# Sharing one power call between two norms ahead of a state-space layer, normalising rows on two engines, and putting two projections ahead of the step-size products

## The chip, the cores and the metric

The kernel runs on one core of a Trainium2 chip. The metric is the device time of one launch in microseconds (us). The five engines are TensorE (PE in the profile, with its weight loads as PEld), VectorE (DVE), ScalarE (ACT), GpSimd (POOL) and SyncE (SP, which here only issues DMAs). Each engine goes through its own list of instructions in order; semaphores tie the lists together.

## What is computed

The input x has 2 sequences of 1024 tokens with 128 features. Four layers follow each other, each of the form "x plus layer(layernorm(x))": attention with 16 heads, a mixture of 8 experts, a state-space layer, and the same mixture of experts again. The change lies in the third. Cut to what it touches:

```python
x = x + L_ssm(layernorm(x))            # layernorm: (x - mean) / sqrt(var + eps)

def L_ssm(x):
    res = x
    u = x * rsqrt(mean(x * x) + eps) * norm_w      # a second norm, over the same 128 features
    z, xBC, dt = split(u @ in_proj_w.T, [256, 256 + 512])   # gate, convolution input, 4 step sizes
    xBC = silu(conv(xBC) + conv_b)                 # 4 taps along the sequence, per channel
    dt = softplus(dt + dt_bias)
    ...                                            # scan in chunks, times silu(z), norm
    return res + y @ out_proj_w.T
```

A row that has been through the layernorm has mean zero and mean square var / (var + eps), so the second norm's factor can be had from the variance: it is one over the square root of that value plus eps.

## The kernel before

The 2048 tokens lie in SBUF as 16 tiles of 128 tokens (partition: token in tile; free: features). `x` is the running sum, `xn` its normalised form, `meanvar` mean and variance by tile. The tiles are handled in two halves `b` of eight tiles (one sequence each). The order of the work on every engine is written out by hand, and so are the semaphores. `link` on DVE makes the next instruction wait for the one before.

The entry of the state-space layer, which is `state_space(k)` on each engine with k = 2:

- DVE adds the expert outputs that come back from DRAM (`add_experts`, L905), then takes statistics of a half (L721, L724) and writes variance plus eps into `rstd` (L727).
- GpSimd raises it to the power -1/2 (`rsqrt`, L572), half by half. DVE then makes the second norm's argument in `rms` (L969 to L971, three small products per half), and GpSimd raises that to -1/2 as well. So there are four power calls, each over 8 columns.
- DVE normalises all sixteen tiles into `xn` (L974). ScalarE multiplies them by `rms` into `un` (L1215, a Copy with a per-row scale), in halves. GpSimd adds `xn` to `x` (L667), which is the residual.
- TensorE transposes `un` in four groups of four tiles (`transpose_tiles`, L1306); ScalarE copies each group into `xnT` (`transposed`, L1094).
- TensorE multiplies all four groups by the step-size weights (L1560); ScalarE copies the product (L1219); after two projections TensorE transposes it (L1576), and DVE makes softplus of it (`softplus`, L943 to L958), with one exponential on ScalarE (L1221) in the middle. The last product there is `log_decay`.
- `project(n)` (L1569) multiplies one 512-token part by 128 columns of the input weights. The first sixteen (`early`) come here: eight for the convolution, eight for the gate. ScalarE copies each out (`projected`, L1230, or L1232 with SiLU for a gate) and makes the first tap (`first_tap`, L1238); DVE adds the other three taps (`convolve`, L986); ScalarE applies SiLU with the bias (`activate`, L1244).
- Then come the chunks (from L1595 on TensorE), two sequences in turn, sixteen in all.

On DVE softplus stands ahead of all convolutions:

```python
link(dve.tensor_scalar(neg_a[:], neg_a[:], -1.0, None, ALU.mult))
softplus()
...
for u in range(CONV * BATCH):
    convolve(u)
```

Of the kernel before, what the change touches and what calls it, by code (L numbers as in the profile page):

```python
# [9 lines left out]
ALU = mybir.AluOpType  # L10
# [3 lines left out]
P = 128  # L14
# [53 lines left out]
def bass_hybrid(nc, t, out, stage=9):  # L68

    ctx = ExitStack()  # L70
    with ctx:
# [65 lines left out]
        rms = sb("rms", [P, TILES])  # L137
# [144 lines left out]
        m_w = sem("m_w")  # L282
        s_nega = sem("s_nega")
# [277 lines left out]
        def _(pool):  # L561
# [99 lines left out]
            def state_space(k):  # L661
                pool.memset(before_conv[:, :, :, 0:TAPS - 1], 0.0).then_inc(m_pad, 1)
                rsqrt(k, rstd)
                rsqrt(k + 1, rms)

                pool.wait_ge(m_xn, BATCH)
                pool.tensor_tensor(x[:], x[:], xn[:, :, 0:D], ALU.add).then_inc(m_res, 1)  # L667
# [38 lines left out]
            if stage >= 3:  # L706
                experts(1, 4)

        @block.vector
        def _(dve):  # L710
# [8 lines left out]
            def layernorm(b, k):  # L719
# [5 lines left out]
                link(ins)  # L725
                tl = slice(b * BT, (b + 1) * BT)
                dve.tensor_scalar(rstd[:, tl], meanvar[:, tl, 1], EPS, None, ALU.add).then_inc(s_ln, 1)  # L727
# [210 lines left out]
            def softplus():  # L938

                v, e, z, z2, p, q = (sp_tmp[:, i, :] for i in range(6))  # L940
                by_head = "p (t h) -> p t h"
# [4 lines left out]
                dve.scalar_tensor_tensor(q, v, -1.0, v, ALU.mult, ALU.min).then_inc(m_dt, 1)  # L946
                dve.wait_ge(m_de, 1)
# [13 lines left out]
            def state_space(k):  # L961
                for b in range(BATCH):
                    add_experts(0, [2 * b, 2 * b + 1])
                    layernorm(b, k)
                for b in range(BATCH):

                    tl = slice(b * BT, (b + 1) * BT)
                    dve.wait_ge(s_rstd, 2 * k + b + 1)
                    link(dve.tensor_tensor(rms[:, tl], meanvar[:, tl, 1], rstd[:, tl], ALU.mult))  # L969
                    link(dve.tensor_tensor(rms[:, tl], rms[:, tl], rstd[:, tl], ALU.mult))  # L970
                    dve.tensor_scalar(rms[:, tl], rms[:, tl], EPS, None, ALU.add).then_inc(s_ln, 1)  # L971
                for b in range(BATCH):
                    for i in range(b * BT, (b + 1) * BT):
                        ins = dve.tensor_scalar(xn[:, i, 0:D], x[:, i, :], meanvar[:, i, 0:1], rstd[:, i:i + 1],  # L974
                                                ALU.subtract, ALU.mult)
                    ins.then_inc(m_xn, 1)
                dve.wait_ge(s_nega, 1)
                link(dve.tensor_scalar(neg_a[:], neg_a[:], -1.0, None, ALU.mult))
                softplus()
# [12 lines left out]
                for u in range(CONV * BATCH):  # L992
                    convolve(u)

# [82 lines left out]
            if stage >= 3:  # L1077
                experts(1, 4)
# [5 lines left out]
        def _(act):  # L1084
# [111 lines left out]
            def state_space(kt):  # L1196
# [97 lines left out]
        def _(pe):  # L1294
# [250 lines left out]
            def state_space(kt):  # L1545
# [11 lines left out]
                pe.wait_ge(m_wc, 5)  # L1557
                for q in range(4):
                    pe.wait_ge(s_trc, 4 * kt + q + 1)
                    ins = pe.matmul(bank[4][q * QUAD:(q + 1) * QUAD, :], wdtT[:], xnT[:, q * HALF:(q + 1) * HALF],  # L1560
                                    start=True, stop=True)
                ins.then_inc(m_lt, 1)

# [7 lines left out]

                for n in range(2):
                    project(n)
                pe.wait_ge(m_lc, 1)
# [3 lines left out]
                for n in range(2, early):  # L1578
                    project(n)
# [137 lines left out]
```

## Time and profile before

| what | value |
|---|---|
| runs shown | 816.51, 820.06 and 820.30 us, median 820.06 |
| profiled execution, its own time | 812.7 us |
| its span from first to last instruction | 810.9 us |
| mean granted clock of TensorE | 0.929 of full |
| busy: PE, DVE, ACT, POOL | 681.9, 572.8, 409.4, 199.5 us |

The profile is of one execution, and every start time counts from the first instruction of that span. "Busy" is the time in which an engine had an instruction under way. Such a share is a mean over four layers with different limits, so it says little about a stretch of some 50 us; that is what the rows below are for. The chain of waits goes back from the last instruction, at each step to what released it.

### The profile page before, as it was taken

The numbers are of one execution on the slowest core, as the hardware profiler recorded it, in microseconds if no ns is written. First come the engines' busy times: TensorE is split into PE (matmuls) and PEld (weight loads), VectorE is DVE, ScalarE is ACT, GpSimd is POOL, SyncE is SP. The second block draws the span as 40 slices with busy tenths as digits, with TensorE's granted clock in tenths as the row PEclk, the third lists the DMA queues.
The fourth block names the chain that finished last, engine by engine and source line by source line (L and its number), as shares of the span: only waits on it lengthen the run. The fifth ranks groups of instructions, "written<-read, shape, count | busy, mean of one in ns | idle before, by whom it ended". The sixth has DMA issues, their size and how long they took to land.

```text
span 810.9 us, 11705 instructions
## 1 busy us (share of the span) xinstructions
PE 681.9 (84%) x4283; PEld 368.9 (45%) x4283; DVE 572.8 (71%) x1082; ACT 409.4 (50%) x792; POOL 199.5 (25%) x229
## 2 busy tenths in 40 slices
PE   5398999999999999999877879917678797788990
PEld 3243333333333433333223667803146696357780
DVE  3687888888888898888416953344868777696331
ACT  1134877877777787777863212106655431331210
POOL 4343200000000000000100442443134564145242
PEclk9695999999999999999998999967799999799996
DMA  4220232222233356520000122020000000011304
GB/s 120 47 32 1 39 64 50 48 49 49 50 52 53 53 81 78 65 28 9 2 0 1 37 63 79 27 68 1 0 0 1 1 2 1 0 34 51 94 27 120
DMA packets 42944, 31.99 MB, mean 39 GB/s; under 512 B 10428, under 2 KB 38120, under 8 KB 42888
## 3 DMA queue, kind: packets, MB, share of 16 engines
q1 hardware_dynamic: 38360, 25.53, 17.3%
q0 software_dynamic: 2368, 4.41, 1.7%
q10 hardware_dynamic: 2160, 1.31, 0.6%
q8 instruction: 34, 0.56, 0.3%
q14 instruction: 22, 0.18, 0.1%
HBM read 12.74 MB, written 9.86 MB: 28 GB/s over the span
## 4 chain that ended last, share of the span: by engine, by line
PE 51%; DVE 21%; issue 10%; POOL 7%; ACT 5%; DMA 4%; SPq 1%; ACTq 0%; POOLq 0%; DVEq 0%
PE obank L1381 14%; PE ebank L1367 9%; PE mbank L1344 7%; PE tbank L1367 5%; POOL y_dram L658 4%; DVE xbc L986 4%; DVE before L873 4%; DVE before L871 2%; ACT probs L1141 2%; PE mbank L1520 1%; DVE stats L721 1%; PE mbank L1391 1%; DVE xn L732 1%; PE mbank L1600 1%; DMA gathered<-y_dram 1%
## 5 line engine op out<-in xcount | busy, mean ns | idle before, releaser
L765 DVE TENSOR_REDUCE negmax<-mbank 128x2 f32<-128x1024 f32 x256 | 302.6, 1221 | 41.7 <-PE mbank L1344 41.2
L1141 ACT ACTIVATE probs<-ebank 128x512 f32<-128x512 f32 x336 | 188.0, 603 | 58.0 <-PE ebank L1367 36.7
L1367 PE MATMUL ebank<-qs,ks 64*128 64x512 f32 x336 | 136.4, 480 | 4.1 <-ACT probs L1141 3.2
L1381 PE MATMUL obank<-probs,values 128*32 128x512 f32 x1024 | 138.1, 612 | 0.0
L1344 PE MATMUL mbank<-ks,qs 33*128 33x512 f32 x512 | 116.0, 438 | 15.4 <-DMA ks<-halves 13.3
L1141 ACT ACTIVATE probs<-tbank 128x512 f32<-128x512 f32 x176 | 106.3, 604 | 13.0 <-PE ebank L1367 10.6
L1367 PEld LDWEIGHTS ebank<-qs,ks 64*128 64x128 f32 x336 | 53.9, 187 | 97.0 <-ACT probs L1141 72.0
L1367 PE MATMUL tbank<-qs,ks 64*128 64x512 f32 x176 | 83.7, 475 | 3.0 <-ACT probs L1141 2.0
L1344 PEld LDWEIGHTS mbank<-ks,qs 33*128 33x128 f32 x512 | 52.8, 191 | 34.7 <-issue 15.4
L1367 PEld LDWEIGHTS tbank<-qs,ks 64*128 64x128 f32 x176 | 33.0, 188 | 53.4 <-ACT probs L1141 49.4
L647 POOL DMA_INDIRECT sorted_dram<-xn,slot x32 | 39.0, 1219 | 68.9 <-DVE slot L858 61.6
L658 POOL DMA_INDIRECT y_dram<-y_sb,dest x42 | 39.4, 939 | 62.2 <-DVE y_sb L935 53.1
L623 POOL TENSOR_TENSOR x<-x,att 128x128 f32<-128x128 f32 x16 | 7.3, 459 | 187.2 <-DVE att L787 187.2
L1166 ACT ACTIVATE hidden<-mbank,b1T 128x320 f32<-128x320 f32 x28 | 14.8, 527 | 76.3 <-PE mbank L1520 76.3
L986 DVE SCALAR_TENSOR_TENSOR xbc<-before_conv,conv_w,xbc 128x512 f32<-128x512 f32 x48 | 42.0, 887 | 3.8 <-ACT xbc L1238 2.7
L873 DVE TENSOR_SCALAR before<-prow,r 128x512 bf16<-128x512 f32 x96 | 39.4, 482 | 0.0
L612 POOL TENSOR_TENSOR maxparts<-maxall,zeros 128x16 fp32r<-128x16 f32 x16 | 3.5, 221 | 142.5 <-DVE maxall L776 142.5
L1569 PE MATMUL mbank<-xnT,winT 128*128 128x512 f32 x48 | 29.7, 727 | 8.6 <-ACT before_conv L1230 6.4
L1520 PE MATMUL mbank<-sortedT,w 128*128 128x320 f32 x112 | 35.0, 461 | 0.0
L1381 PEld LDWEIGHTS obank<-probs,values 128*32 128x32 f32 x1024 | 20.2, 108 | 32.5 <-ACT probs L1141 22.1
L1462 PE MATMUL obank<-w,hidden 128*128 128x128 f32 x256 | 33.5, 281 | 1.8 <-DVE y_sb L928 1.8
L1487 PEld LDWEIGHTS mbank<-onehot,before 128*128 128x128 bf16 x512 | 21.4, 96 | 28.4 <-DVE before L873 10.9
(231 smaller groups left out, 968.7 us busy)
## 6 DMA issues: line engine op xcount, KB each, us to landing
w<-in_L_ffn_W_dram SPq DMA_DIRECT2D x16, 256.0 KB, 4.4
qs<-halves SPq DMA_DIRECT2D x62, 64.0 KB
ks<-halves SPq DMA_DIRECT2D x62, 64.0 KB
sorted_dram<-zeros SPq DMA_DIRECT2D x2, 1120.0 KB, 11.9
y_dram<-y_sb SPq DMA_DIRECT2D x8, 256.0 KB, 2.5
gathered<-y_dram SPq DMA_DIRECT2D x8, 256.0 KB, 3.8
sorted_x<-sorted_dram SPq DMA_DIRECT2D x14, 129.0 KB, 2.4
x<-in_L_attn_a_x_dram SPq DMA_DIRECT2D x2, 512.0 KB, 5.3
```

The source lines that it names most:

```text
L647: pool.indirect_dma_start(sorted_dram[f][:, :], bass.IndirectOffsetOnAxis(ap=slot[:, i:i + 1], axis=0), xn[:, i, :], None).then_inc(s_scat ...
L658: pool.indirect_dma_start(y_dram[f][:, :], bass.IndirectOffsetOnAxis(ap=dest[0:n, e, m:m + 1], axis=0), y_sb[0:n, yi % 2, m, :], None).the ...
L765: dve.tensor_reduce(negmax[:, p % 2, :, h, i], mbank[:, max_item(m) % 2, :].rearrange("p (u n) -> p u n", u=2), AX.X, ALU.max, negate=True ...
L873: ins = dve.tensor_scalar(before[:, n % RANK_RING, :], columns, pj, None, ALU.is_lt if g < j // 4 else ALU.is_le)
L986: ins = dve.scalar_tensor_tensor(conv_out(u), before_conv[:, c, b, h * HALF + w:h * HALF + w + HALF], conv_w[:, c, w:w + 1], conv_out(u), ...
L1141: act.activation(probs[:, s % PROB_RING, e % 2, e % 4 // 2 * HALF:(e % 4 // 2 + 1) * HALF], exp_bank[item % 3], ACT.Exp, scale=ATT_SCALE). ...
L1344: ins = pe.matmul(mbank[:, item % 2, u * HALF:(u + 1) * HALF], qs[k, slot, i * P:(i + 1) * P], ks[k, slot, h * HALF:(h + 1) * HALF], start ...
L1367: pe.matmul(exp_bank[item % 3], ks[k, slot, i * P:(i + 1) * P], qs[k, slot, h * HALF:(h + 1) * HALF], start=True, stop=True).then_inc(s_ef ...
L1381: ins = pe.matmul(bank[6][q:q + VCOLS, :], values_flat[:, v:v + VCOLS], probs[:, s % PROB_RING, u, h * HALF:(h + 1) * HALF], start=(i == 0 ...
L1462: ins = pe.matmul(bank[6][:, (i % 4) * D:(i % 4 + 1) * D], hidden[:, g % 2, c, (i % 4) * P:(i % 4 + 1) * P], w2[:, 0, c, :], start=(c == 0 ...
L1520: pe.matmul(bank[i][:, 0:CAP], w1[:, e, i * P:(i + 1) * P], sortedT[:, (e - 1) * CAP:e * CAP], start=True, stop=True).then_inc(s_h, 1)
L1569: pe.matmul(bank[n % 4] if n < early else bank[3], winT[:, c * P:(c + 1) * P], xnT[:, b * SEQ + h * HALF:b * SEQ + (h + 1) * HALF], start= ...
```

## The change

Four edits, all at the entry of the state-space layer:

1. The second norm's argument is no longer made from the first norm's result. With v the variance, the product of both factors is one over the square root of v (1 + eps) + eps². DVE writes v + eps and v (1 + eps) + eps² into the two rows of `norms`, and GpSimd raises both in one call per half: two calls of 16 columns in place of four of 8.
2. `un` is made from `x` directly. The first half's eight tiles are done on DVE; the second half's on ScalarE, as Identity with a per-row scale and a per-row bias `shift` (minus mean times factor, one small product on DVE). `xn`, which only the residual needs, is made after that, and GpSimd's residual waits for ScalarE's rows too.
3. On TensorE two projections stand ahead of the step-size products, and a third ahead of their transposes.
4. softplus is cut in two: its entry comes after the first convolution group on DVE, the rest after the second. On ScalarE the copy of the step-size products moves behind the second projection's copy and first tap, the exponential behind the third's.

Counts of the semaphores are adapted (`experts(1, 3)` in place of `experts(1, 4)`).

```diff
@@ gpsimd, state_space
-                rsqrt(k, rstd)
-                rsqrt(k + 1, rms)
+                for b in range(BATCH):
+                    pool.wait_ge(s_ln, 2 * k + b + 1)
+                    both = norms[:, :, b * BT:(b + 1) * BT]
+                    pool.tensor_tensor(both, both, neghalf[:].rearrange("p (a t) -> p a t", a=2), ALU.pow).then_inc(s_rstd, 1)
 
                 pool.wait_ge(m_xn, BATCH)
+                pool.wait_ge(m_un[1], 1)
@@ vector, state_space
                 for b in range(BATCH):
+                    tl = slice(b * BT, (b + 1) * BT)
                     add_experts(0, [2 * b, 2 * b + 1])
-                    layernorm(b, k)
-                for b in range(BATCH):
-
-                    tl = slice(b * BT, (b + 1) * BT)
-                    dve.wait_ge(s_rstd, 2 * k + b + 1)
-                    link(dve.tensor_tensor(rms[:, tl], meanvar[:, tl, 1], rstd[:, tl], ALU.mult))
-                    link(dve.tensor_tensor(rms[:, tl], rms[:, tl], rstd[:, tl], ALU.mult))
-                    dve.tensor_scalar(rms[:, tl], rms[:, tl], EPS, None, ALU.add).then_inc(s_ln, 1)
+                    statistics(b)
+                    dve.tensor_scalar(norms[:, 0, tl], meanvar[:, tl, 1], EPS, None, ALU.add)
+                    dve.tensor_scalar(norms[:, 1, tl], meanvar[:, tl, 1], 1.0 + EPS, EPS * EPS, ALU.mult, ALU.add).then_inc(s_ln, 1)
+                dve.wait_ge(s_rstd, 2 * k + 1)
+                for i in range(BT):
+                    ins = dve.tensor_scalar(un[:, i, :], x[:, i, :], meanvar[:, i, 0:1], norms[:, 1, i:i + 1],
+                                            ALU.subtract, ALU.mult)
+                ins.then_inc(m_un[0], 1)
+                tl = slice(BT, TILES)
+                dve.wait_ge(s_rstd, 2 * k + 2)
+                dve.scalar_tensor_tensor(shift[:, tl], meanvar[:, tl, 0], -1.0, norms[:, 1, tl], ALU.mult, ALU.mult).then_inc(m_shift, 1)
                 for b in range(BATCH):
                     for i in range(b * BT, (b + 1) * BT):
-                        ins = dve.tensor_scalar(xn[:, i, 0:D], x[:, i, :], meanvar[:, i, 0:1], rstd[:, i:i + 1],
+                        ins = dve.tensor_scalar(xn[:, i, 0:D], x[:, i, :], meanvar[:, i, 0:1], norms[:, 0, i:i + 1],
                                                 ALU.subtract, ALU.mult)
                     ins.then_inc(m_xn, 1)
                 dve.wait_ge(s_nega, 1)
                 link(dve.tensor_scalar(neg_a[:], neg_a[:], -1.0, None, ALU.mult))
-                softplus()
...
                 for u in range(CONV * BATCH):
                     convolve(u)
+                    if u == 0:
+                        softplus_in()
+                    if u == 1:
+                        softplus()
@@ scalar, state_space
-                for b in range(BATCH):
-                    act.wait_ge(m_xn, b + 1)
-                    act.wait_ge(s_rstd, 2 * (kt + 1) + b + 1)
-                    for i in range(b * BT, (b + 1) * BT):
-                        ins = act.activation(un[:, i, :], xn[:, i, 0:D], ACT.Copy, scale=rms[:, i:i + 1])
-                    ins.then_inc(s_xn, 1)
+                act.wait_ge(m_shift, 1)
+                for i in range(BT, TILES):
+                    ins = act.activation(un[:, i, :], x[:, i, :], ACT.Identity, bias=shift[:, i:i + 1], scale=norms[:, 1, i:i + 1])
+                ins.then_inc(m_un[1], 1)
                 transposed(kt)
-                act.wait_ge(m_lt, 1)
-                act.activation(dtT[:], bank[4], ACT.Copy).then_inc(m_lc, 1)
-                act.wait_ge(m_dt, 2)
-                act.activation(sp_tmp[:, 1, :], sp_tmp[:, 5, :], ACT.Exp).then_inc(m_de, 1)
...
                     projected(n)
                     if 1 <= n <= CONV * BATCH:
                         first_tap(n - 1)
+                    if n == 1:
+                        act.wait_ge(m_lt, 1)
+                        act.activation(dtT[:], bank[4], ACT.Copy).then_inc(m_lc, 1)
+                    if n == 2:
+                        act.wait_ge(m_dt, 2)
+                        act.activation(sp_tmp[:, 1, :], sp_tmp[:, 5, :], ACT.Exp).then_inc(m_de, 1)
@@ tensor, transpose_tiles and state_space
-                    pe.wait_ge(s_xn, 2 * k + i // 2 + 1)
+                    if k == 2:
+                        pe.wait_ge(m_un[i // 2], 1)
+                    else:
+                        pe.wait_ge(s_xn, 2 * (k if k < 2 else k - 1) + i // 2 + 1)
...
                 pe.wait_ge(m_wc, 5)
+                for n in range(2):
+                    pe.wait_ge(s_trc, 4 * kt + 1)
+                    project(n)
                 for q in range(4):
                     pe.wait_ge(s_trc, 4 * kt + q + 1)
                     ins = pe.matmul(bank[4][q * QUAD:(q + 1) * QUAD, :], wdtT[:], xnT[:, q * HALF:(q + 1) * HALF],
                                     start=True, stop=True)
                 ins.then_inc(m_lt, 1)
...
-                for n in range(2):
-                    project(n)
+                project(2)
                 pe.wait_ge(m_lc, 1)
                 for c in range(4):
                     ins = pe.transpose(bank[4][:, c * P:(c + 1) * P], dtT[:, c * P:(c + 1) * P], ident[:])
                 ins.then_inc(m_dt, 1)
-                for n in range(2, early):
+                for n in range(3, early):
                     project(n)
```

## Rows read from the trace of the kernel before

**Rows 1.** The chain of waits, 586 to 592: start us, us, what

```profile
586.32 0.72 ACT xbc L1244
587.04 1.96 ACT gate L1232 x4
...
589.04 0.55 PE mbank L1595 x3
```

**Rows 2.** DVE in order of time, 536 to 592: start us, us, engine, line, op

```profile
541.12 0.17 DVE L727 TENSOR_SCALAR rstd<-meanvar 128x8 f32<-128x8 f32 x1
541.20 1.29 DVE L905 TENSOR_TENSOR x<-x,gathered 128x512 f32<-128x512 f32 x2
...
547.28 4.18 DVE L974 TENSOR_SCALAR xn<-x,meanvar,rstd 128x128 f32<-128x128 f32 x16
...
561.91 0.23 DVE L943 TENSOR_TENSOR sp_tmp<-ebank,dt_bias 128x64 f32<-128x64 f32 x1 [10.36 <-PE ebank L1576]
...
562.72 0.20 DVE L948 TENSOR_SCALAR sp_tmp<-sp_tmp 128x64 f32<-128x64 f32 x1 [0.32 <-ACT sp_tmp L1221]
...
566.99 19.30 DVE L986 SCALAR_TENSOR_TENSOR xbc<-before_conv,conv_w,xbc 128x512 f32<-128x512 f32 x24
```

**Rows 3.** GpSimd in order of time, 530 to 572, and its one-column power calls

```profile
541.37 2.04 POOL L572 TENSOR_TENSOR rstd<-rstd,neghalf 128x8 f32<-128x8 f32 x1 [8.04 <-DVE rstd L727]
545.13 1.64 POOL L572 TENSOR_TENSOR rstd<-rstd,neghalf 128x8 f32<-128x8 f32 x1 [1.72 <-DVE rstd L727]
546.73 3.25 POOL L572 TENSOR_TENSOR rms<-rms,neghalf 128x8 f32<-128x8 f32 x2
551.55 4.18 POOL L667 TENSOR_TENSOR x<-x,xn 128x2048 f32<-128x2048 f32 x1 [1.58 <-DVE xn L974]
...
L700 POOL TENSOR_TENSOR ysum<-ysum,neghalf x16: 548/548/561, 615.8 to 685.5; 128x1 f32<-128x1 f32 x16
```

**Rows 4.** ScalarE in order of time, 540 to 575; then groups by form, mean ns

```profile
549.45 4.78 ACT L1215 ACTIVATE gate<-xn,rms 128x128 f32<-128x128 f32 x16 [18.99 <-DVE xn L974]
554.14 0.57 ACT L1094 ACTIVATE xnT<-obank 128x512 f32<-128x512 f32 x1
...
565.25 0.60 ACT L1230 ACTIVATE before_conv<-mbank 128x512 f32<-128x512 f32 x1
565.72 0.73 ACT L1238 ACTIVATE xbc<-before_conv,conv_w 128x512 f32<-128x512 f32 x1
...
567.57 1.28 ACT L1244 ACT_TABLE_LOAD   x1
...
L1215 ACT ACTIVATE gate<-xn,rms 128x128 f32<-128x128 f32 x16 | 4.8, 386 | 19.0 <-DVE xn L974 19.0
...
L1202 ACT ACTIVATE winT<-mbank,norm_w 128x512 f32<-128x512 f32 x1 | 0.7, 687 | 6.2 <-PE mbank L1548 6.2
...
L1219 ACT ACTIVATE dtT<-ebank 128x512 f32<-128x512 f32 x1 | 0.6, 597 | 2.0 <-PE ebank L1560 2.0
```

**Rows 5.** TensorE in order of time: transposes, step-size products, one projection at 574 and one at 590

```profile
554.86 1.09 PE L1306 MATMUL obank<-ident,gate 128*128 128x128 f32 x4 [0.94 <-ACT xnT L1094]
555.74 1.06 PE L1306 MATMUL tbank<-ident,gate 128*128 128x128 f32 x4
556.73 2.67 PE L1560 MATMUL ebank<-xnT,wdtT 128*32 128x512 f32 x8
...
574.16 2.07 PE L1569 MATMUL mbank<-xnT,winT 128*128 128x512 f32 x2 [1.11 <-ACT before_conv L1230]
...
590.54 1.02 PE L1569 MATMUL mbank<-xnT,winT 128*128 128x512 f32 x2
```

**Rows 6.** Stretches: window, us, busy (and count) of PE, PEld, DVE, ACT, POOL, granted clock, DMA

```profile
558.00:560.00 2.00, 2.00 (x7) 0.44 (x3) 0.00 (x0) 0.57 (x1) 0.00 (x0) 0.63 0.00 0
560.00:562.00 2.00, 2.00 (x9) 1.07 (x8) 0.09 (x1) 0.03 (x1) 0.00 (x0) 1.00 0.00 0
600.00:610.00 10.00, 5.80 (x28) 3.68 (x28) 8.96 (x17) 3.42 (x9) 3.61 (x4) 0.83 0.00 0
```

More of the change, by code:

```diff
@@ L136, in bass_hybrid @@
         sp_tmp = sb("sp_tmp", [P, 6, TILES * SHEADS])
-        rms = sb("rms", [P, TILES])
+        norms = sb("norms", [P, 2, TILES])
+        shift = sb("shift", [P, TILES])
         ysum = sb("ysum", [P, TILES])
@@ L282, in bass_hybrid @@
         m_w = sem("m_w")
+        m_un = [sem(f"m_un{b}") for b in range(BATCH)]
+        m_shift = sem("m_shift")
         s_nega = sem("s_nega")
@@ L706, in _ @@
             if stage >= 3:
-                experts(1, 4)
+                experts(1, 3)
         @block.vector
@@ L717, in link, with statistics @@
                 dve.wait_ge(s_dve, steps[0])
-            def layernorm(b, k):
+            def statistics(b):
                 for i in range(b * BT, (b + 1) * BT):
@@ L725, in layernorm @@
                 link(ins)
+            def layernorm(b, k):
+                statistics(b)
                 tl = slice(b * BT, (b + 1) * BT)
@@ L936, in y_out, with softplus_in @@
                                       b2[0:CAP - 2 * P, e, :], ALU.add).then_inc(s_yc, 1)
-            def softplus():
-                v, e, z, z2, p, q = (sp_tmp[:, i, :] for i in range(6))
-                by_head = "p (t h) -> p t h"
+            def softplus_in():
+                v, q = sp_tmp[:, 0, :], sp_tmp[:, 5, :]
                 dve.wait_ge(m_dt, 1)
@@ L946, in softplus @@
                 dve.scalar_tensor_tensor(q, v, -1.0, v, ALU.mult, ALU.min).then_inc(m_dt, 1)
+            def softplus():
+                v, e, z, z2, p, q = (sp_tmp[:, i, :] for i in range(6))
                 dve.wait_ge(m_de, 1)
@@ L962, in state_space @@
                 for b in range(BATCH):
+                    tl = slice(b * BT, (b + 1) * BT)
                     add_experts(0, [2 * b, 2 * b + 1])
-                    layernorm(b, k)
-                for b in range(BATCH):
-                    tl = slice(b * BT, (b + 1) * BT)
-                    dve.wait_ge(s_rstd, 2 * k + b + 1)
-                    link(dve.tensor_tensor(rms[:, tl], meanvar[:, tl, 1], rstd[:, tl], ALU.mult))
-                    link(dve.tensor_tensor(rms[:, tl], rms[:, tl], rstd[:, tl], ALU.mult))
-                    dve.tensor_scalar(rms[:, tl], rms[:, tl], EPS, None, ALU.add).then_inc(s_ln, 1)
+                    statistics(b)
+                    dve.tensor_scalar(norms[:, 0, tl], meanvar[:, tl, 1], EPS, None, ALU.add)
[8 more added lines that the diff above has]
+                dve.scalar_tensor_tensor(shift[:, tl], meanvar[:, tl, 0], -1.0, norms[:, 1, tl], ALU.mult, ALU.mult).then_inc(m_shift, 1)
                 for b in range(BATCH):
                     for i in range(b * BT, (b + 1) * BT):
-                        ins = dve.tensor_scalar(xn[:, i, 0:D], x[:, i, :], meanvar[:, i, 0:1], rstd[:, i:i + 1],
+                        ins = dve.tensor_scalar(xn[:, i, 0:D], x[:, i, :], meanvar[:, i, 0:1], norms[:, 0, i:i + 1],
                                                 ALU.subtract, ALU.mult)
@@ L1077, in _ @@
             if stage >= 3:
-                experts(1, 4)
+                experts(1, 3)
             if stage == 1 or stage >= 3:
@@ L1555, in state_space @@
                 transpose_tiles(kt, un)
[L1557 to L1562, printed above, removed]
                 def project(n):
@@ L1570, in project @@
                               xnT[:, b * SEQ + h * HALF:b * SEQ + (h + 1) * HALF], start=True, stop=True).then_inc(m_zx, 1)
+                pe.wait_ge(m_wc, 5)
                 for n in range(2):
+                    pe.wait_ge(s_trc, 4 * kt + 1)
                     project(n)
+                for q in range(4):
+                    pe.wait_ge(s_trc, 4 * kt + q + 1)
+                    ins = pe.matmul(bank[4][q * QUAD:(q + 1) * QUAD, :], wdtT[:], xnT[:, q * HALF:(q + 1) * HALF],
+                                    start=True, stop=True)
+                ins.then_inc(m_lt, 1)
+                project(2)
                 pe.wait_ge(m_lc, 1)
```

## The prediction

> **What bounds the kernel now.** I read the chain of waits first, around the place that the diff touches. The state-space layer begins when the gathered expert outputs land, and until its first chunk at 589.04 one thread runs through it [rows 1]. The reader is to see that ScalarE's last SiLU and four gates, from 586.32, stand ahead of that chunk, and further back on the same chain the step-size products (L1560, at 556.73 [rows 5]), two projections and four transposes, which DVE waits for. Then I read DVE in order of time [rows 2]: it is free from 551.55 and waits 10.36 us for the transposed step sizes at 561.91; from there to 586.30 it does softplus and 24 convolution taps (19.30 us) with no gap but one of 0.32. So the time of this stretch is: the moment at which DVE gets its first work, plus 24.39 us. Whatever starts the taps earlier moves the end of the stretch by as much, and nothing else does. GpSimd, ScalarE and TensorE [rows 3 to 5] were read for the prices of the steps in front, and the granted clock [rows 6] because TensorE comes out of a long idle time there: the level is 1.2 GHz until 559.5 (0.63 over 558 to 560, so 1.48 of these 2 us were at half) and 2.4 GHz after it.
>
> **The change, part by part.** The two halves of the 2048 rows are handled as before in turn; I follow the second one, since it ends last. No DMA is added or moved.
>
> Statistics. L727 is replaced by two small operations per half; a second one issued behind it starts 0.08 us later, as L905 does behind L727 (541.12, 541.20) [rows 2]. Two of them lie ahead of the second power call: 545.13 becomes 545.29. The four power calls become two of 16 columns. No row has 16 columns: 1 column takes 0.55 (L700), 8 take 1.64 [rows 3], so a column costs 0.157 and 16 take 2.90. Bounds are 1.64 (columns free) and 3.28 (two calls in a row); I take 2.90, which the two rows give. The first call ends near 544.7 even if it is slowed as its forerunner was (2.04 beside L905), and is not waited for. The second ends at 548.19. The six small products for rms, which stood between the power calls, are not in this chain any more.
>
> At 541.37 the power call took 2.04 beside DVE's two-input adds, against 1.64 at 545.13; beside the normalising rows of L974 two calls took 3.25, or 1.63 each [rows 2, 3]. The Trainium skill, GPSIMD Engine Reference, section Specifications, says that GpSimd shares its SBUF interfaces with VectorE and is held up by DVE instructions in a two-port mode or with two SBUF inputs. By it the new normalising on DVE, if it ran in a two-port mode, would stretch the second call by a quarter, 0.7 us, and the gain would be 2.8; the calls of 1.63 beside the same kind of instruction speak against it, and the sum goes without it.
>
> Normalising. The first half's eight rows (half of L974's 4.18, 2.09 us) run on DVE while the second power call runs, 545.3 to 547.4, and TensorE transposes them early; nothing waits for that. The second half: one small product on DVE (0.2 us, about as long as L948 with its 64 columns [rows 2]; to 548.41), then ScalarE from 548.46. L1215 did 16 rows in 4.78 at 0.386 each, so one starts 0.293 behind another [rows 4]. The new form reads a per-row bias as well as a scale. A second per-row operand is in no row; the first costs 0.09 (L1202 0.687 against L1219 0.597, same size) [rows 4]. Bounds are 0 and 0.09 per row; I take 0.09, its nearest row: seven steps of 0.383 and 0.476 are 3.16 us, to 551.62. The 16 rows of xn now run behind the small product, 548.4 to 552.6, and the residual add on GpSimd (4.18 us, L667) to 556.8; DVE has nothing else until the first tap, and nobody needs the sum before the chunks. GpSimd's added wait for ScalarE's rows (551.62) is over before its older one for xn (552.6); behind both stand only the segments, which need the log decays.
>
> The Trainium skill, ScalarE: Activation LUTs, section What ACT_TABLE_LOAD costs, gives about 93 ns for each per-row operand of an activation. By it the eight rows cost 0.74 more than with a scale alone, which speaks against the change and makes the gain 3.5. The trace agrees for the first operand (0.09); no row shows a second.
>
> ScalarE's first copy starts 0.09 before the last row's end (554.14) [rows 4] and takes 0.57: 552.10. TensorE follows 0.15 later (554.86 after 554.71), the next group 0.88 behind, the next product 0.99 behind that [rows 5]: 552.25, 553.13, 554.12. The early transposes don't bring the projections forward, since all four groups stand ahead of them in TensorE's queue.
>
> Moved projections. What follows at 554.12 is now two projections, not the step-size products (2.67, L1560). At half clock the first takes 2.07 (574.16) and the second 1.71 more; at full clock 1.02 (590.54) and 0.86 [rows 5]. The clock rose 4.6 us after the second pair of transpose groups began (554.86 to 559.5) [rows 5, 6]; the same distance from 552.25 is 556.9, so I take 557: first at 556.19, second half slow, half fast, at 557.45. Bounds are 556.0 (full clock throughout) and 557.9 (half throughout). ScalarE's copy of the second starts at 557.48, its first tap 0.47 later (565.25, 565.72) and takes 0.73 [rows 4]: 558.68. DVE's first tap starts at about 558.7.
>
> From there DVE does the same work as from 561.91 on, in another order: one group of three taps, the entry of softplus, another group, the rest. Of the old 24.39 us, 0.32 was a wait for ScalarE's exponential, which now runs under a tap group. So 24.07 from 558.7 ends at 582.8, against 586.30: **3.5 us**. The cover: step-size products, ScalarE's copy and four transposes must be through when the first taps end, at 558.7 + 2.4 = 561.1 (an eighth of the 19.30). After 557.45 there are at most 2.0 for the products, 0.6 for the copy with the third projection beside it, and 0.6 for the transposes: 560.7, so 0.4 us of margin. If the clock stays at half through this, projection and transposes add 1.8 us, the margin goes and about 1.3 us become a wait. On ScalarE the copy of the step sizes now waits for its products between two taps, with the third projection's copy, the second tap and the exponential queued behind it; DVE wants that tap at 561.5, when softplus has been entered, and the exponential only behind the second tap group. The log decays come at 568.6 (558.7, twice 2.4 and about 5.1 of softplus), 1.6 us later than now; segments and sums that read them are due at the first chunk, near 585.5.
>
> Behind this stretch SiLU, four gates, chunks and the second expert layer have the same instructions, each waiting for the one before, so they move by 3.5 us as a whole. The profiled execution's 812.7 becomes 809.2. The runs shown have a median of 820.06, 7.4 above it; I take the 3.5 from the median: **816.5**, 0.43% less. About 0.5% (4.1 us) is what a measurement of this kernel can tell from no change: the three runs themselves lie 3.8 us apart.
>
> **The rivals.**
> The second operand of ScalarE is free: eight times 0.09 is 0.7, gain 4.2, 815.8, just faster. For it: both operands are read per row alike; against: the first one shows a price.
> The clock rises before 555.5, so that both projections are mostly fast: 1.0 to 1.5 us more, gain 4.5 to 5.0, 815.3. For it: TensorE is now at work on the early groups from 547.5; against: it idles between, about 549.5 to 552.2, and in the trace two pairs of groups with a 0.9 us gap did not raise the clock.
> The clock rises late, and DVE waits for the step sizes between its first two tap groups: first tap 0.45 later, 1.3 wait, gain 1.7, 818.3. The wait is only moved then.
> The second power call is held up by DVE's rows beside it as the first one was by the adds (2.04 for 1.64, a quarter of 2.9): gain 2.8, 817.2.
> Identity on ScalarE brings in a table load of 1.28, as L1244 shows one ahead of its SiLU [rows 4]: gain 2.2, 817.8. Against: Copy and Relu stand between exponentials in the expert layers without a load.
> Slower: TensorE loses the full clock more often in the chunk loop, since its idle gaps lie elsewhere. Between 600 and 610 the mean was 0.83, so 3.4 us at half [rows 6]; such a stretch makes a projection 2.07 instead of 1.02 [rows 5], and costs up to 1.7. To be measurably slower the shift of 3.5 must be eaten and 4.1 added: 7.6 us, five more such stretches. Two more only cancel the gain. With five: 824.2. Against: the loop is dense, and its second half, bound by TensorE, is at full clock.
>
> **How the numbers follow.** My forecast 0.32; power held up 0.06; late clock 0.12; table load 0.04; these four, and so no measurable change, are 0.54. The free operand 0.18 and the early clock 0.20 make faster 0.38. Slower 0.08. The forecast with its own bounds (power 1.64 to 3.28, which is 0.8 less, DVE's first half being the limit then, or 0.4 more; operand; clock) gives gains from 1.4 to 6.5, so 813.6 to 818.7. The range adds a microsecond each way, since the median of three runs is no better known and part of the low clock stretches may move: 812.6 to 819.7. It leaves out the slower case, half of it beyond the upper end, and the best bounds all together.
>
> **What would show it.** Two power calls of 128x16 near 2.9 us, the second from 545.3 counted from the gather's landing as here; ScalarE's eight rows at a step of 0.38; the first tap on DVE about 3.2 us before the old start of softplus (561.91); no wait of over 0.3 us on DVE from there to the last tap, which ends 3.5 us earlier; the chunk loop as long as before. It is wrong if DVE shows a wait for the transposed step sizes or for ScalarE's exponential, if the power call is over 3.3, if the first tap starts before 557.7 or after 560, or if the chunk loop changes its length by more than 2 us.

## The result, and the profile after

The changed kernel took 809.73 us (median of nine runs, 807.15 to 811.78) beside 817.80 us of the kernel before (nine runs, 813.23 to 820.30): a ratio of 0.9912 with an interval of 0.9890 to 0.9934, so some 7.2 us, or 0.9%, faster. Three later comparisons of the same two kernels gave ratios of 0.9949, 0.9941 and 0.9934, or 4.2, 4.8 and 5.4 us. The four together say about 5.4 us (0.66%). Four executions in the later comparisons, one of 878.9 us and three near 1451 us, are in none of these ratios and differences.

The profiled execution took 807.15 us (span 805.3, mean clock 0.933). The chain of waits after, from the second power call to the first chunk (start us, us, what); its end answers to [rows 1]:

```profile
543.99 2.94 POOL norms L669
546.95 0.18 DVE shift L990
...
547.15 3.18 ACT gate L1235 x8
550.33 0.49 ACT xnT L1116
...
550.96 1.09 PE obank L1331 x4
552.05 0.85 PE tbank L1331 x4
552.90 2.33 PE mbank L1587 x4
555.25 0.60 ACT before_conv L1246
555.85 0.62 ACT xbc L1254
...
556.57 0.76 DVE xbc L1004
...
580.57 0.72 ACT xbc L1260
581.29 1.96 ACT gate L1248 x4
583.24 0.04 issue
583.29 0.55 PE mbank L1621 x3
```

The chain is the one that the prediction drew: power call, one small product, eight rows on ScalarE, a copy, two transpose groups, two projections, copy, first tap. The step-size products stand nowhere in it. Then DVE in order of time, for [rows 2] (in brackets the idle time ahead and its releaser):

```profile
537.46 1.65 DVE L727 BATCH_NORM_STATS2 stats<-x 128x6 f32<-128x128 f32 x8
...
543.81 2.14 DVE L985 TENSOR_SCALAR gate<-x,meanvar,norms 128x128 f32<-128x128 f32 x8
546.95 0.17 DVE L990 SCALAR_TENSOR_TENSOR shift<-meanvar,norms 128x8 f32<-128x8 f32 x1 [0.99 <-POOL norms L669]
547.03 4.19 DVE L993 TENSOR_SCALAR xn<-x,meanvar,norms 128x128 f32<-128x128 f32 x16
...
556.57 2.33 DVE L1004 SCALAR_TENSOR_TENSOR xbc<-before_conv,conv_w,xbc 128x512 f32<-128x512 f32 x3 [5.27 <-ACT xbc L1254]
...
565.71 14.82 DVE L1004 SCALAR_TENSOR_TENSOR xbc<-before_conv,conv_w,xbc 128x512 f32<-128x512 f32 x18
```

DVE has no waits between the first tap and the last. "Landing" below is the start of the first statistics, 537.46 here and 538.76 before: the change begins behind it, so stretches are counted from it. GpSimd in order of time, for [rows 3], and ScalarE's eight rows as a group (duration min/median/max in ns, first and last start), for [rows 4]:

```profile
540.14 3.30 POOL L669 TENSOR_TENSOR norms<-norms,neghalf 128x16 f32<-128x16 f32 x1 [8.29 <-DVE norms L982]
543.99 2.92 POOL L669 TENSOR_TENSOR norms<-norms,neghalf 128x16 f32<-128x16 f32 x1 [0.54 <-DVE norms L982]
551.30 4.16 POOL L673 TENSOR_TENSOR x<-x,xn 128x2048 f32<-128x2048 f32 x1 [4.38 <-DVE xn L993]
565.87 2.93 POOL L681 TENSOR_TENSOR seg<-after,log_decay 128x512 f32<-128x512 f32 x2 [10.42 <-DVE log_decay L970]
```

```profile
L1235 ACT ACTIVATE gate<-x,shift,norms x8: 477/478/493, 547.1 to 549.9; 128x128 f32<-128x128 f32 x8
```

TensorE in order of time and four stretches, for [rows 5, 6] (window, its length, busy us and count of PE, PEld, DVE, ACT, POOL, granted clock, DMA share, GB/s); the last window is the chunk loop up to the last layer's statistics:

```profile
550.96 1.09 PE L1331 MATMUL obank<-ident,gate 128*128 128x128 f32 x4 [2.98 <-ACT xnT L1116]
551.84 1.06 PE L1331 MATMUL tbank<-ident,gate 128*128 128x128 f32 x4
552.69 2.52 PE L1587 MATMUL mbank<-xnT,winT 128*128 128x512 f32 x4
555.14 1.07 PE L1596 MATMUL ebank<-xnT,wdtT 128*32 128x512 f32 x8
```

```profile
552.00:554.00 2.00, 2.00 (x7) 1.37 (x6) 0.00 (x0) 1.19 (x2) 2.00 (x1) 0.51 0.00 0
554.00:556.00 2.00, 2.00 (x11) 0.35 (x9) 0.00 (x0) 1.35 (x3) 1.45 (x1) 1.00 0.01 4
600.00:610.00 10.00, 8.88 (x53) 6.48 (x52) 9.18 (x19) 4.16 (x9) 3.66 (x4) 0.91 0.01 2
583.29:680.65 97.36, 83.84 (x596) 69.51 (x596) 73.79 (x183) 39.28 (x78) 50.08 (x60) 0.95 0.00 1
```

The same loop before (589.04 to 686.44) was 97.40 us long:

```profile
589.04:686.44 97.40, 83.78 (x596) 69.35 (x596) 73.86 (x183) 39.28 (x78) 50.05 (x60) 0.95 0.00 1
```

So the two profiles differ by 5.6 us in span: 4.45 between landing and first chunk (45.83 after, 583.29 - 537.46; 50.28 before, 589.04 - 538.76), 1.30 ahead of landing, where the change has no hand and the trace before shows 3.4 us of half clock from 487.8 that the one after lacks, and -0.2 behind.

### The profile page after: what moved, and what is told of

Its sections match the earlier page's. It is cut to its first block, busy times and chain, and to the rows that moved or that the text cites. A ratio compares the mean times of both kernels' runs of the same rounds, so it can differ in the third digit from the quotient of the medians.

```text
span 805.3 us, 11699 instructions
## 1 busy us (share of the span) xinstructions
PE 679.2 (84%) x4283; PEld 368.5 (46%) x4283; DVE 573.9 (71%) x1087; ACT 408.2 (51%) x784; POOL 198.8 (25%) x227
## 4 chain that ended last, share of the span: by engine, by line
PE 51%; DVE 21%; issue 10%; POOL 7%; ACT 5%; DMA 5%; SPq 1%; ACTq 0%; POOLq 0%; DVEq 0%
PE obank L1406 14%; PE ebank L1392 9%; PE mbank L1369 7%; PE tbank L1392 5%; POOL y_dram L661 4%; DVE xbc L1004 4%; DVE before L882 4%; DVE before L880 2%; ACT probs L1163 2%; DVE stats L727 1%; PE mbank L1416 1%; PE mbank L1545 1%; DVE xn L741 1%; PE mbank L1626 1%; DMA gathered<-y_dram 1%
## 5 line engine op out<-in xcount | busy, mean ns | idle before, releaser
L774 DVE TENSOR_REDUCE negmax<-mbank 128x2 f32<-128x1024 f32 x256 | 302.5, 1221 | 42.6 <-PE mbank L1369 42.3
```

Source lines behind the costliest of these rows:

```text
L774: dve.tensor_reduce(negmax[:, p % 2, :, h, i], mbank[:, max_item(m) % 2, :].rearrange("p (u n) -> p u n", u=2), AX.X, ALU.max, negate=True ...
```

## The experiments

Theory 1: the gain is the stretch from landing to first chunk alone, and what the clock does there sets its size. Theory 2: part of the 7.2 us comes from elsewhere, the moved places of tiles in SBUF and semaphores (`norms`, `shift` and three semaphores are new, `rms` is gone). All stages are from the profiles, in us; "first tap", "last tap" (its end) and "first chunk" count from landing; "clock" is when the granted clock reached 2.4 GHz, counted from the start of the first projection.

| kernel | first tap | last tap | first chunk | chunk loop | clock | ratio to before (interval) |
|---|---|---|---|---|---|---|
| before | 28.23 | 47.53 | 50.28 | 97.40 | +0.1 | 1 |
| changed | 19.11 | 43.07 | 45.83 | 97.36 | +1.28 | 0.9912 (0.9890 to 0.9934) |
| e1_after_again | 19.03 | 42.98 | 45.74 | 99.32 | +1.10 | 0.9949 (0.9930 to 0.9968) |
| e8_after_third | 19.53 | 43.48 | 46.24 | 97.35 | +2.10 | 0.9941 (0.9920 to 0.9962) |
| e14_after_fourth | 19.06 | 43.03 | 45.79 | 100.51 | +1.18 | 0.9934 (0.9908 to 0.9960) |
| e12_same_layout | 20.22 | 44.18 | 46.93 | 98.90 | +4.27 | 0.9943 (0.9921 to 0.9965) |
| e2_layout_only | 28.18 | 47.47 | 50.23 | 97.37 | | 0.9978 (0.9965 to 0.9992) |
| e11_layout_again | 27.63 | 46.93 | 49.68 | 99.03 | | 0.9994 (0.9974 to 1.0015) |
| e13_before_itself | 28.31 | 47.60 | 50.35 | 99.45 | | 0.9985 (0.9968 to 1.0003) |
| e3_norms_only | 25.31 | 44.60 | 47.36 | 98.91 | | 0.9980 (0.9968 to 0.9992) |
| e4_order_only | 22.59 | 46.55 | 49.31 | 97.37 | +3.08 | 0.9968 (0.9950 to 0.9986) |
| e5_warm_clock | 17.69 | 41.78 | 44.54 | 97.35 | before it | 0.9906 (0.9871 to 0.9941) |
| e6_rows_on_dve | 16.42 | 43.75 | 46.51 | 97.40 | | 0.9946 (0.9924 to 0.9967) |
| e7_fused_warm | 16.18 | 40.14 | 42.90 | 97.31 | before it | 0.9911 (0.9887 to 0.9935) |
| e9_segments_late | 20.21 | 42.85 | 45.61 | 99.35 | +4.35 | 0.9917 (0.9885 to 0.9949) |
| e10_best | 13.27 | 35.92 | 38.67 | 99.50 | before it | 0.9841 (0.9811 to 0.9872) |

Kernels with no difference in the chunk loop took 97.3 to 100.5 us for it: before 97.40 and again 99.45, changed 97.36 and again 100.51.

**The changed kernel again, no edit**, beside other kernels on the same chip:

> The changed kernel once more, beside the kernel before on one chip. Theory 1 (all of the gain lies between the landing of the gathered expert outputs and the first chunk; the trace after shows 4.45 us there): 4 to 5 us faster, ratio about 0.9945, and the 7.2 us of the result is partly scatter of the executions. Theory 2 (the changed kernel is also faster elsewhere, by a shifted layout of SBUF or code): 6.5 to 8 us again, ratio about 0.991. The stretch from the landing to the first chunk's transposes on TensorE should again last 4 to 5 us less than in the kernel before (50.3 us there), whichever is right.

> The changed kernel a third time, on one chip with the three variants. If the whole gain lies in the stretch: 4.5 us under the kernel before, ratio 0.9945, and landing to first chunk 45.7 to 45.9. If something else in the program gained too: 6 us or more.

> The changed kernel beside it. If its gain is that of the stretch (3 to 4.5 us by the moment at which the clock rises): ratio 0.994 to 0.996. If the 7 us of the result belong to the change: ratio 0.990 to 0.992.

4.2, 4.8 and 5.4 us, with the stretch at 45.74, 46.24 and 45.79. The first 7.2 us did not come back.

**Where the new tiles lie.** e2 and e11 give the kernel before the new tiles and semaphores, unused; e12 gives the changed kernel the old places; e13 is the kernel before beside itself.

```diff
 # e2, e11: before, with
+        norms = sb("norms", [P, TILES])
+        shift = sb("shift", [P, TILES])
...
+        m_un = [sem(f"m_un{b}") for b in range(BATCH)]
+        m_shift = sem("m_shift")
 # e12: changed, with the old tile back in its place and the new ones at the end
-        norms = sb("norms", [P, 2, TILES])
-        shift = sb("shift", [P, TILES])
+        rms = sb("rms", [P, TILES])
...
+        norms = sb("norms", [P, 2, TILES])
+        shift = sb("shift", [P, TILES])
```

> The kernel before with the two tiles and the three semaphores of the change declared and not used, so that all later tiles stand 128 bytes further on. Theory 1: no change, within 1 us, ratio 0.999 to 1.001. Theory 2: 2 to 3 us faster, ratio about 0.997.

> The kernel before with unused tiles and semaphores once more. If the layout is worth something: 1 to 3 us faster again. If the first reading was scatter: within 1 us, and its stages within 0.2 us of those of the kernel before at the same granted clock.

> The changed kernel with its new tiles at the end, so that all other tiles lie where they lay in the kernel before. If the layout is worth 1 to 3 us: 2 to 3.5 us under the kernel before, ratio about 0.9965. If not: 4 to 5.5 us, ratio 0.993 to 0.995, as the changed kernel.

> The kernel before as a kernel of its own against the kernel before: nothing differs. If the comparison tells no more than its interval says: ratio within 0.998 to 1.002. Stages: 50 us from landing to first chunk, 49.7 to 50.3 by the moment at which the clock rises; 97 to 99.5 for the chunks and 124 to 127 for the last layer by where the clock falls.

e2 alone spoke for theory 2 (0.9978, an interval that leaves out 1). Its repeat gave 0.9994, the kernel before beside itself 0.9985, and the changed kernel kept its gain in the old layout (0.9943). Theory 2 falls. What remains of e2's reading is a lesson in size: 0.2% is what these comparisons can show where nothing differs, and an interval need not say so.

**Half of the change each.** e3 keeps the shared power call and the rows on two engines with the old order; e4 has the new order alone.

```diff
 # e3: changed, with this on DVE and TensorE, and the copy and the exponential
 # back ahead of the projections on ScalarE
+                softplus_in()
+                softplus()
                 for u in range(CONV * BATCH):
                     convolve(u)
-                    if u == 0:
-                        softplus_in()
-                    if u == 1:
-                        softplus()
...
-                project(2)
...
-                for n in range(3, early):
+                for n in range(2, early):
 # e4: before, with the changed kernel's order at these places
```

> The shared power call and the rows on two engines alone; step-size products ahead of all projections and softplus ahead of all convolutions as before. Step-size products start about 2.7 us earlier after the landing (their start was 18.7 after the second half's first add at 538.03), everything behind them moves by as much. Theory 1: 2.7 us faster, ratio 0.9967. Theory 2: 4 to 6 us faster.

> The new order alone: two projections ahead of the step-size products, softplus in two parts between the first convolution groups; four power calls and rows on ScalarE as before. The first tap starts about 0.6 us ahead of the old entry of softplus and a wait of 0.3 us for the exponential is hidden. Theory 1: 0.9 us faster, not to be told from no change, ratio 0.999; with an early rise of the clock 1.7. Theory 2: 2 us or more faster only if the layout matters, which this kernel does not shift, so 0.9 as well.

By the profiles the norms bring 2.9 us (50.28 to 47.36) and the order 1.0 (to 49.31); together 3.9, where the whole change has 4.0 to 4.5. The timed ratios missed what was expected of them, in opposite directions: 0.9980 where 0.9967 was expected for e3, 0.9968 where 0.999 was for e4. They lie within 0.2% of each other and don't rank the halves, and e3's is no lower than that of e2, which changes nothing; so the split rests on one profile of each.

**The clock.** e5 adds six matmuls into a bank that nobody reads here, three ahead of the first transposes and three between second and third, so that TensorE is at work where it idled (4.48 and 2.74 us in the trace):

```diff
-                transpose_tiles(kt, un)
+                def warm(count):
+                    for _ in range(count):
+                        pe.matmul(bank[5], w1[:, 0, 0:P], w1[:, 0, :], start=True, stop=True)
+                pe.wait_ge(s_ln, 2 * kt + 1)
+                warm(3)
+                transpose_tiles(kt, un, range(0, 2))
+                warm(3)
+                transpose_tiles(kt, un, range(2, 4))
```

> The changed kernel with six products whose result nobody reads on TensorE, three ahead of the first transposes and three between the second and the third group, to bring the clock to 2.4 GHz earlier. They leave the output as it is. Theory 1 (the clock on the path from the second transposes to the first tap is worth what its rows say): two transpose groups 0.45 instead of 0.88 apart, two projections 1.9 instead of 2.4, first tap 1.2 to 1.4 us earlier, landing to first chunk 44.5 instead of 45.8. Rival (ScalarE's copies set the pace there, not TensorE): first tap within 0.3 us of 19.1 after the landing. Total 0.9 to 1.4 us under the changed kernel by theory 1.

TensorE in order of time in e5, third transposes on, and in e12, where the clock came late:

```profile
551.44 0.63 PE L1331 MATMUL obank<-ident,gate 128*128 128x128 f32 x4 [1.29 <-ACT xnT L1116]
551.92 0.63 PE L1331 MATMUL tbank<-ident,gate 128*128 128x128 f32 x4
552.39 1.88 PE L1595 MATMUL mbank<-xnT,winT 128*128 128x512 f32 x4
```

```profile
550.04 1.06 PE L1332 MATMUL tbank<-ident,gate 128*128 128x128 f32 x4
550.90 3.62 PE L1588 MATMUL mbank<-xnT,winT 128*128 128x512 f32 x4
554.45 1.40 PE L1597 MATMUL ebank<-xnT,wdtT 128*32 128x512 f32 x8
```

Two projections are 1.88 us at full clock, 3.62 at half, and 2.52 in the changed kernel's profile. With the clock up, the first tap comes at 17.69 and the stretch is 44.54, 1.2 to 1.7 shorter than in the four profiles of the changed kernel. So ScalarE's copies, the rival, don't set the pace there. The timed 0.9906 lies below the 0.9941 of the changed kernel in the same comparison (e8), but the two intervals overlap: the price rests on the profiles.

**All rows on DVE.** e6 normalises the second half on DVE too (2.14 us for eight rows, where ScalarE took 3.18) and hands over each four tiles; e7 is e6 with e5's matmuls and with the residual as a scaled sum on DVE, no GpSimd add.

```diff
 # e6
-                dve.scalar_tensor_tensor(shift[:, tl], meanvar[:, tl, 0], -1.0, norms[:, 1, tl], ALU.mult, ALU.mult).then_inc(m_shift, 1)
+                for i in range(BT, TILES):
+                    ins = dve.tensor_scalar(un[:, i, :], x[:, i, :], meanvar[:, i, 0:1], norms[:, 1, i:i + 1],
+                                            ALU.subtract, ALU.mult)
+                    if i % 4 == 3:
+                        ins.then_inc(m_un[1], 1)
...
 # e7, besides
-                pool.tensor_tensor(x[:], x[:], xn[:, :, 0:D], ALU.add).then_inc(m_res, 1)
...
+                link(dve.tensor_scalar(grow[:], norms[:, 0, :], 1.0, None, ALU.add))
+                for i in range(TILES):
+                    ins = dve.tensor_scalar(x[:, i, :], x[:, i, :], grow[:, i:i + 1], shift[:, i:i + 1],
+                                            ALU.mult, ALU.add)
```

> The changed kernel with all sixteen rows on DVE, signalled by group of four, and ScalarE free to copy the first two groups at once. Theory 1 (DVE stands idle there for 5.3 us, and ScalarE's rows at 0.386 lie on the path): third group's transposes start about 2.8 us earlier, first tap 2.1 to 2.6 us earlier, but the residual add on GpSimd, 4.2 us, now lies beside the first taps and may give 1 to 1.5 us back as the segments do; landing to first chunk 43.5 to 45. Rival (no contention): 43.4. Total 1 to 2.4 us under the changed kernel.

> All rows on DVE, the residual as one product and sum per tile on DVE in place of xn and the add on GpSimd, and the six products that keep TensorE's clock up. The first tap should start 3 to 3.5 us earlier than in the changed kernel, without GpSimd beside the taps; landing to first chunk 42.3 to 42.8, total 3 to 3.5 us under the changed kernel and about 7.5 under the kernel before, if the stretch alone decides.

e6's first tap comes 2.7 us earlier (16.42), its first chunk 0.7 later (46.51, where 43.5 to 45 was expected). The chain of waits, and GpSimd in order of time, in e6:

```profile
555.17 4.13 DVE xbc L1008
559.30 0.02 issue
559.32 0.76 DVE xbc L1008
```

```profile
554.56 4.18 POOL L673 TENSOR_TENSOR x<-x,xn 128x2048 f32<-128x2048 f32 x1 [6.36 <-DVE xn L997]
```

One tap took 4.13 us where the next takes 0.76: it stood until GpSimd's residual add, from 554.56 to 558.74, was over. The add was no longer than elsewhere (4.16 after). So the whole gain went into a new wait, on an engine that the tap has no semaphore from. In the changed kernel the add ends at 555.46, 1.1 us ahead of the first tap: that was all the slack. e7, without the add, holds what it gains up front: its first three taps take 2.33 us together, and the stretch is 42.90 (42.3 to 42.8 expected). Its timed ratio, 0.9911, is no lower than e5's.

**GpSimd's segments behind the taps.**

```diff
                         pool.wait_ge(m_dec, 1)
+                        pool.wait_ge(m_conv, CONV * BATCH)
```

> The changed kernel, but GpSimd makes the first two segments only when the eight convolution groups are through, not when the log decays are. Theory (GpSimd's products with two inputs hold up DVE's taps, as the rows-on-DVE kernel shows with the residual): the 18 taps behind softplus take 13.5 instead of 14.8 us, landing to first chunk 44.5 instead of 45.8, since the segment products on TensorE come 3.3 us after the last tap and one segment takes 1.0. Rival (the taps are slow there for another reason): 14.8 again and no change.

The last 18 taps on DVE, and the segments on GpSimd, in e9:

```profile
567.36 13.51 DVE L1005 SCALAR_TENSOR_TENSOR xbc<-before_conv,conv_w,xbc 128x512 f32<-128x512 f32 x18
```

```profile
581.01 2.04 POOL L682 TENSOR_TENSOR seg<-after,log_decay 128x512 f32<-128x512 f32 x2 [25.01 <-DVE xbc L1005]
```

The same taps as a group, in the changed kernel and in e9 (duration min/median/max in ns):

```profile
L1004 DVE SCALAR_TENSOR_TENSOR xbc<-before_conv,conv_w,xbc x18: 741/752/1410, 565.7 to 579.8; 128x512 f32<-128x512 f32 x18
L1005 DVE SCALAR_TENSOR_TENSOR xbc<-before_conv,conv_w,xbc x18: 745/752/752, 567.4 to 580.1; 128x512 f32<-128x512 f32 x18
```

The taps take 1.3 us less (14.82 after) and the segments 0.9 less (2.93). The two had held each other up in turn: two of the 18 taps took 1.41 us, the others some 0.75, and each segment took 1.48, not 1.04. It was so before the change as well (24 taps in 19.30 [rows 2]). The clock rose late in this profile and cost 1.1 of it back, so the stretch was 45.61, where 44.5 was expected.

**All of it.** e10 has the rows on DVE, warm matmuls, four projections of the first half of the tokens ahead of the second half's transposes, softplus one tap group later, the residual on DVE in its wait for the first chunk, and the segments late.

```diff
+                warm(3)
+                transpose_tiles(kt, un, range(0, 2))
...
+                for n in range(4):
                     project(n)
+                transpose_tiles(kt, un, range(2, 4))
                 for q in range(4):
...
                     convolve(u)
                     if u == 1:
+                        softplus_in()
+                    if u == 2:
                         softplus()
+                for i in range(TILES):
+                    ins = dve.tensor_scalar(x[:, i, :], x[:, i, :], grow[:, i:i + 1], shift[:, i:i + 1],
+                                            ALU.mult, ALU.add)
```

> All that the runs point to: rows on DVE, TensorE kept at its upper clock, four projections ahead of the second pair of transpose groups, the residual as one product and sum per tile on DVE in the gap between the last tap and the first chunk, segments behind the taps. First tap about 13 us after the landing instead of 19.1, DVE without a gap from there, landing to first chunk 38.3 to 39.5. Total 6.3 to 7.5 us under the changed kernel, 10.5 to 12 under the kernel before, ratio 0.985 to 0.987.

DVE in order of time in e10:

```profile
550.76 2.14 DVE L989 TENSOR_SCALAR gate<-x,meanvar,norms 128x128 f32<-128x128 f32 x8 [1.00 <-POOL norms L670]
...
554.55 4.57 DVE L1001 SCALAR_TENSOR_TENSOR xbc<-before_conv,conv_w,xbc 128x512 f32<-128x512 f32 x6 [1.57 <-ACT xbc L1253]
...
577.40 5.64 DVE L1016 TENSOR_SCALAR x<-x,grow,shift 128x128 f32<-128x128 f32 x16
```

The residual's rows as a group:

```profile
L1016 DVE TENSOR_SCALAR x<-x,grow,shift x16: 328/330/1075, 577.4 to 582.7; 128x128 f32<-128x128 f32 x16
```

803.05 us beside 815.03, 0.9841: 13.0 us faster than the kernel before. The profile shows 11.6 in this stretch (50.28 to 38.67). The profiled execution was the slowest of the six (807.16), and against the profile before it lost some 6 of these 11.6 again outside the stretch: 2.5 ahead of landing, 2.1 in the chunk loop, 1.5 behind it. DVE's wait ahead of the first tap is 1.57 us where it was 5.27, and the residual fills the time in which it waited for the first chunk. This kernel beats both.

## Why the prediction was wrong, point by point

**Power call.** As put: 2.92 for 16 columns (2.90 said), started 6.53 us after landing (543.99 - 537.46; said 545.29 - 538.76, the same). The first call, beside the adds, took 3.30 and was not waited for; the second, beside DVE's rows, was not held up, and that rival falls.

**ScalarE's rows.** 3.18 (3.16 said), the second operand not free: 478 ns a row, where one operand took 386 [rows 4]. So the free-operand rival falls; so does the one of the table load, since none stands ahead of L1235. The Trainium skill, ScalarE: Activation LUTs, section What ACT_TABLE_LOAD costs, gives about 93 ns for each per-row operand; the trace agrees, with 92 for the second.

**From landing to the first projection** 15.23 us (552.69 - 537.46), said 15.36 (554.12 - 538.76). The small steps of copies and transposes hold within 0.15; the largest miss is the first projection, 0.85 us behind the last transposes' start where 0.99 was said.

**"So I take 557": the first term that failed.** The prediction let the clock rise 2.9 us into the projections, from the one distance in the trace before (4.6 us behind the third transposes). It rose 1.28 in, and from the first projection to the first tap it took 3.88 us (552.69 to 556.57), not 4.56: 0.7 earlier. The first tap came 19.11 after landing, not 19.9. This is the early-clock rival, which had 0.20; it gave a gain of 4.5 to 5.0 for the stretch, and 4.45 was measured where the sum said 3.5. Six profiles with this same order of TensorE's work show that the term was no number but a spread: clock at +1.10, +1.18, +1.28, +2.10, +4.27 and +4.35, first tap from 19.03 to 20.22. The Trainium skill, TensorE: Matmul & The Clock Gate, Part 1: The HAM clock gate, says that the moment of the rise differs between runs of one kernel; the four profiles of the changed kernel agree, 1.10 to 2.10 us in. A forecast should have held both ends, 1.2 us apart.

**The late clock.** A late rise came (e9 and e12, 4.3 us into the projections, so both projections at half clock), but DVE's wait for the step sizes did not: in e12 the clock rose 0.7 us into the products, which took 1.40, and the work between first and last tap was 23.96, as with the early one. The rival's price had the third projection and the transposes at half clock as well; no profile shows a rise that late.

**DVE behind the first tap.** 23.96 us to the last tap's end (24.07 said), no wait over 0.3. That was closer than the prediction saw: it gave GpSimd's residual add no part in the first tap, and the add ended 1.1 us ahead of it (e6). The chunk loop and the last layer kept their lengths, so all of the stretch's gain reached the end. The slower rival, five more stretches at half clock in the chunk loop, found no support in the pair of profiles (0.95 and 0.95; the loop's second half, which it put at full clock, was at 0.96 before); but as the loop of one unchanged kernel varies by 2 to 3 us between executions, the test set for it ("by more than 2 us") could not have been decided by one profile.

**"I take the 3.5 from the median": the second term that failed**, and the larger. The forecast lies 6.8 us above the 809.73. Of these, 2.3 are the start: 820.06 was the median of three runs, and nine gave 817.80. 0.9 are the longer gain in the stretch, 0.7 of them the clock. The other 3.6 belong to the first comparison, whose medians stand 8.07 apart: with the later medians' differences of 2.7, 5.8 and 4.5 in its place, less the same 4.45, they are -1.7, 1.3 and 0.1. Most of it lies in the kernel before, whose median was 817.80 there and 813.99 to 815.89 later; the changed kernel's was 809.73 there and 810.12 to 811.27 later. Nothing was allowed for the start's own error beyond a microsecond.

**"No measurable change" was wrong.** 3.5 us stood just inside the bound of 0.5%; the stretch's 4.0 to 4.5 stand around it (0.5% is 4.1 us). All four ratios are over it (0.51% to 0.88%) and none of their intervals holds 1, though those of the three later ones reach back under 0.5% (to 0.32%, 0.38% and 0.40%).

**Still open:** the four comparisons mean 5.4 us, the profiles 4.2 for the stretch (mean of 50.28, 50.23, 49.68 and 50.35 less that of 45.83, 45.74, 46.24 and 45.79). The 1.1 between them is no more than the kernel before differs from itself (0.15%, 1.2 us), and no stage outside the stretch shows it (the spans of the same eight executions differ by only 2.7 in the mean), but it isn't shown to be scatter either.

## What to carry to other kernels

Find the first work item of the engine that then never stops: what stands ahead of it is worth its full length, and what can be moved behind it is free as long as it doesn't hold that engine up, as GpSimd's add did in e6. Where a price hangs on when TensorE's clock rises, write down the time at both levels, and if the path is short of work ahead of it, put matmuls there, which here gave 1.2 to 1.7 us for some 7 us of idle engine. A baseline of three runs is known to no better than its spread, so forecast a difference, and don't let a range hang on the start.

## What the runs showed of the hardware that was not expected

A DVE operation can stand still until a GpSimd operation beside it is over, and the other way round. One tap, which has two inputs in SBUF, took 4.13 us, not 0.76, under a 4.18 us add (e6). Beside the segments the two engines waited in turn: two taps at 1.41 us and both segments at 1.48, where apart no tap took over 0.75 and a segment 1.04 (e9). Rows with one input in SBUF and two per-row operands can stand too: under e10's two segments two of the residual's rows took up to 1.08 us, the others 0.33. The normalising rows beside a power call did not: in e6 eight took 2.14 us beside it and eight 2.14 after it. No semaphore shows it; in the chain it looks like a slow instruction. The Trainium skill, GPSIMD Engine Reference, section Specifications, says that the SBUF interfaces are shared and that DVE instructions in a two-port mode or with two SBUF inputs contend there. The taps agree, and show that the one who waits can be DVE; in which mode the rows ran, no run here shows.
